# Transposed q/k/v projection and stacks filled through memory in a four-layer kernel on one core

**Profile.** How to read it: one execution, slowest core, us unless ns; L and a number is a source line. 1 busy time by engine, 2 the same in 40 slices (tenths; PEclk the granted TensorE clock), 3 DMA queues, 4 the chain that set the end, 5 groups by cost and what they waited for, 6 DMA issues and landing times.

```text
span 908.1 us, 16051 instructions
## 1 busy us (share of the span) xinstructions
PE 746.7 (82%) x5932; PEld 583.3 (64%) x5932; DVE 665.5 (73%) x1631; ACT 509.2 (56%) x929; POOL 537.5 (59%) x442
## 2 busy tenths in 40 slices
PE   4172567889989898989898989898989897977762
PEld 3151445576868686868686868686868676755452
DVE  3836485878888888888888888888888887766110
ACT  0021252738484848484849494949494847583520
POOL 3605050518585858585858586867676763545654
PEclk9575798989999999999999999999999999999866
DMA  6100214040404040403040404031212112120000
GB/s 192 46 13 0 58 24 83 1 82 2 71 25 71 25 71 25 71 25 71 24 72 24 71 25 70 26 66 30 62 34 58 27 52 32 52 32 1 13 13 12
DMA packets 112062, 39.73 MB, mean 44 GB/s; under 512 B 102440, under 2 KB 105456, under 8 KB 111984
## 3 DMA queue, kind: packets, MB, share of 16 engines
q1 hardware_dynamic: 111984, 38.71, 20.6%
HBM read 21.66 MB, written 16.78 MB: 42 GB/s over the span
## 4 chain that ended last, share of the span: by engine, by line
PE 47%; DVE 28%; ACT 15%; POOL 5%; issue 4%; DMA 1%; SPq 0%; POOLq 0%; ACTq 0%; DVEq 0%
ACT kT L808 6%; PE pA L474 6%; PE pC L682 5%; PE pB L579 5%; PE pS L601 4%; PE pC L662 4%; PE pA L492 4%; DVE nmax L1198 4%; ACT qT L808 3%; PE pA L504 3%; PE pA L460 3%; PE pS L639 3%; PE pO L617 2%; PE pA L518 2%; ACT pt L819 2%
## 5 line engine op out<-in xcount | busy, mean ns | idle before, releaser
L1332 POOL TENSOR_TENSOR rn<-ss,minus_half 128x16 f32<-128x16 f32 x64 | 188.5, 2958 | 68.5 <-DVE ss L1010 68.5
L819 ACT ACTIVATE pt<-pS 128x512 f32<-128x512 f32 x256 | 148.6, 608 | 97.9 <-PE pS L601 97.3
L1198 DVE TENSOR_REDUCE nmax<-pB 128x2 f32<-128x512 f32 x256 | 166.3, 684 | 28.4 <-PE pB L579 28.2
L1383 POOL TENSOR_TENSOR hid_lo<-hr,hid 128x512 fp32r<-128x512 f32 x64 | 92.1, 1440 | 16.3 <-ACT hid L859 16.3
L601 PE MATMUL pS<-qT,kT 98*128 98x256 bf16 x512 | 94.3, 279 | 2.5 <-DMA qT<-nmaxT 2.1
L579 PE MATMUL pB<-kT,qT 96*128 96x256 bf16 x512 | 89.2, 275 | 7.1 <-ACT kT L808 3.9
L1364 POOL TENSOR_TENSOR hsum<-hsum,hsq 128x512 f32<-128x512 f32 x48 | 61.1, 1273 | 48.7 <-ACT hsq L852 48.7
L1359 POOL TENSOR_TENSOR hr<-hr 128x512 f32<-128x512 f32 x64 | 68.9, 1077 | 23.0 <-ACT hr L840 22.1
L662 PE MATMUL pC<-x3T,w1T 128*128 128x256 f32 x256 | 71.3, 309 | 8.1 <-DVE x3T_lo L1257 4.9
L617 PE MATMUL pO<-pt,v_ext 128*32 128x256 f32 x1024 | 69.9, 391 | 4.2 <-ACT pt L819 4.2
L682 PE MATMUL pC<-w2T,hid 128*128 128x256 f32 x256 | 67.9, 301 | 1.4 <-DVE ms L1261 1.4
(11 more groups left out here) (182 smaller groups left out, 1952.0 us busy)
## 6 DMA issues: line engine op xcount, KB each, us to landing
qkv_scratch<-qkv SPq DMA_DIRECT2D x16, 768.0 KB, 3.2
pos<-qkv_scratch SPq DMA_DIRECT2D x16, 768.0 KB, 7.0
xa<-in_x SPq DMA_DIRECT2D x16, 256.0 KB, 2.8
out_y<-y SPq DMA_DIRECT2D x16, 256.0 KB, 2.0
pt<-in_wfc SPq DMA_DIRECT2D x1, 1024.0 KB, 5.7
pt<-in_wproj SPq DMA_DIRECT2D x1, 1024.0 KB, 4.7
qkv<-in_const SPq DMA_DIRECT2D x1, 512.0 KB, 3.8
x<-in_qkvT SPq DMA_DIRECT2D x2, 256.0 KB
```

Of the source, the lines that this page charges most:

```text
L819: act.activation(pt[:, (h // 4) % 2, h % 4].rearrange("p s n -> p (s n)"), pS[h % 2][:], ACT.Exp).then_inc(S["probs"], 1)
L1198: dve.tensor_reduce(nmax[:, h * SIDES:(h + 1) * SIDES], pB[h % 2][:].rearrange("p (s k) -> p s k", s=SIDES), AX.X, ALU.max, negate=True).t ...
L1332: pool.tensor_tensor(rn[:].rearrange("p s m -> p (s m)")[:, at], ss[:].rearrange("p s m -> p (s m)")[:, at], minus_half[:, at], ALU.pow).t ...
L1383: pool.tensor_tensor(hid_lo[:, 2 * g:2 * g + 2].rearrange("p c n -> p (c n)"), hr[:, g % 2, :], hid[:, 2 * g:2 * g + 2].rearrange("p c n - ...
```

**Old kernel.**

| quantity | value |
|---|---|
| time, median of two runs | 911.68 us |
| profiled execution, its own time | 909.93 us |
| profiled execution, span | 908.1 us |
| PE (TensorE) busy | 746.7 us, 82%, 5932 matmuls |
| DVE (VectorE) busy | 665.5 us, 73% |
| ACT (ScalarE) busy | 509.2 us, 56% |
| POOL (GpSimd) busy | 537.5 us, 59% |
| DMA packets, bytes | 112062, 39.73 MB |
| chain that ended last | PE 47%, DVE 28%, ACT 15%, POOL 5% |

**Reference program.**

```python
x = _layernorm(x + _L0_attn_ref(x, W_q, W_kv, W_o))
x = _layernorm(x + _L0_ffn_ref(x, ...))
# _L1_attn_ref, H = 16, L = 256, D_H = 16
qkv = jnp.einsum('bld,ed->ble', x, W_qkv)
qkv = qkv.reshape(b, 3, H, L, D_H)
Q, K, V = (qkv[:, 0], qkv[:, 1], qkv[:, 2])
scores = jnp.einsum('bhqd,bhkd->bhqk', Q, K) * D_H ** (-0.5)
attn = jax.nn.softmax(scores, axis=-1)
out = jnp.einsum('bhqk,bhkd->bhqd', attn, V)
out = out.transpose(0, 2, 1, 3).reshape(b, L, D_IN)
return jnp.einsum('bld,ed->ble', out, W_o)
# then the feed-forward layer with ternary weights and its layer norm
```

**Change tried.** The weights of the q/k/v projection become the stationary operand and tokens the moving one, so the result has features on partitions. Three copies a batch write the first bfloat16 part of q and k, and v, in the order of the heads' rows; VectorE and ScalarE form the other two parts once for q and k together. Each part goes to memory in one transfer of 64-byte runs (v: 128-byte runs), and twelve transfers a batch read the parts straight into the six row blocks of `qT` and `kT` (512-byte runs). v comes back in one transfer, is turned by four transposes and copied to `v_ext`. The steps `b_stack`, `b_stack_sb`, `b_split_q`, `b_split_k` and `b_v` are gone. The scale of the scores moves into the exponential. Preparation steps (`w_...`) stand in ORDER among the others, and the order of all engines is new.

```diff
-            def g_write(i, k):
+            def g_out(i, k, n):
+                if n == 0:
+                    sp.wait_ge(S["qkv_sb"], nth(i, PER["qkv_sb"], 3))
+                    if has(i):
+                        sp.wait_ge(S["qk_in"], before(i, PER["qk_in"]))
+                elif n == 1:
+                    sp.wait_ge(S["mid_done"], nth(i, PER["mid_done"], 1))
+                else:
+                    sp.wait_ge(S["low_done"], nth(i, PER["low_done"], 1))
+                sp.dma_start(scratch[n].rearrange("(u p n) -> p u n", p=P, n=2 * HD),
+                             flat2(qk_part[n]).rearrange("p (u n) -> p u n", n=2 * HD)).then_inc(S[PART_OUT[n]], 16)
+
+            def g_in(i, k, n):
+                sp.wait_ge(S[PART_OUT[n]], nth(i, PER[PART_OUT[n]], 16))
+                if n == 0:
+                    if has(i, 2):
+                        sp.wait_ge(S["score_ready"], before(i, PER["score_ready"], back=2))
+                for w, (dst, parts) in enumerate(((qT[k], Q_PARTS), (kT[k], K_PARTS))):
+                    for r, part in enumerate(parts):
+                        if part == n:
+                            sp.dma_start(dst[r * HD:(r + 1) * HD, :].rearrange("d (h n) -> d h n", h=HEADS),
+                                         scratch[n].rearrange("(w h d n) -> w d h n", w=2, h=HEADS, d=HD)[w]
+                                         ).then_inc(S["qk_in"], 16)
+
+            def g_v_out(i, k):
...
+                sp.dma_start(v_scratch.rearrange("(h p n) -> p h n", p=P, n=2 * HD),
+                             flat2(vT).rearrange("p (h n) -> p h n", n=2 * HD)).then_inc(S["v_out"], 16)
+
+            def g_v_in(i, k):
...
+                sp.dma_start(v_heads[:], v_scratch.rearrange("(a p n) -> p a n", p=P, n=T)).then_inc(S["v_in"], 16)
...
             def g_qkv(i, n):
...
-                for s in ((n,) if n < 2 else range(SIDES)):
-                    lo, hi = (0, 512) if n < 2 else (512, 768)
-                    at = s * D if n == 2 else 0
+                for half in range(2):
+                    cols = slice((2 * n + half) * P, (2 * n + half + 1) * P)
                     for c in range(CH):
-                        ins = three_passes(pA[1][:, at:at + hi - lo], (xgT[:, s, c, :], xgT_lo[:, s, c, :]),
-                                           w_qkv[:, c, lo:hi], w_qkv_lo[:, c, lo:hi],
-                                           first=(c == 0), last=(c == CH - 1))
+                        passes = ((w_qkv, xgT), (w_qkv_lo, xgT), (w_qkv, xgT_lo))
+                        for q, (w, part) in enumerate(passes):
+                            ins = pe.matmul(pA[1][:, half * T:(half + 1) * T], w[:, c, cols], part[:, c, :],
+                                            start=(c == 0 and q == 0), stop=(c == CH - 1 and q == 2))
...
-            def b_stack(i, g):
...
-                for u in range(8):
-                    ins = pe.transpose(pBb[g % 2][0:STACK, u * P:(u + 1) * P],
-                                       st[:, 8 * (g % 4) + u].rearrange("p a b -> p (a b)"), identb[:])
-                ins.then_inc(S["stackt_ready"], 1)
...
             def b_max(i, k, h):
                 if h == 0:
-                    pe.wait_ge(S["stackt_sb"], nth(i, PER["stackt_sb"], 8))
+                    pe.wait_ge(S["qk_in"], nth(i, PER["qk_in"], 192))
...
+            def e_vt(i, k):
+                pe.wait_ge(S["v_in"], nth(i, PER["v_in"], 16))
...
+                for s in range(SIDES):
+                    for a in range(2):
+                        ins = pe.transpose(pO[:, (2 * s + a) * P:(2 * s + a + 1) * P],
+                                           v_heads[:, a, s * P:(s + 1) * P], ident)
+                ins.then_inc(S["vt_ready"], 1)
...
             def g_qkv_sb(i, n):
...
+                cut = tokens(n)
+                bank = pA[1][:].rearrange("p (h n) -> p h n", h=2)
+                act.copy(every_third(qk_part[0], n, cut), bank[:, :, 0:cut])
+                first = 3 * cut + n - 2 * ROWS
+                act.copy(vT[:, first:first + 3 * (T - cut - 1) + 1:3, :].rearrange("p n h -> p h n"), bank[:, :, cut:]
+                         ).then_inc(S["qkv_sb"], 1)
+
+            def g_mid(i, k):
+                act.wait_ge(S["rest_done"], nth(i, PER["rest_done"], 3))
...
+                act.copy(flat2(qk_part[1]), flat2(qk_rest)
+                         ).then_inc(S["mid_done"], 1)
...
-            def b_stack_sb(i, k, g):
...
-                dst = qT[k] if g < 4 else kT[k]
-                act.copy(dst[0:STACK, (g % 4) * 1024:(g % 4 + 1) * 1024],
-                         pBb[g % 2][0:STACK, :]).then_inc(S["stackt_sb"], 1)
...
+            def g_rest(i, n):
+                dve.wait_ge(S["qkv_sb"], nth(i, PER["qkv_sb"], n + 1))
...
+                cut = tokens(n)
+                dve.tensor_tensor(every_third(qk_rest, n, cut), pA[1][:].rearrange("p (h n) -> p h n", h=2)[:, :, 0:cut],
+                                  every_third(qk_part[0], n, cut), ALU.subtract).then_inc(S["rest_done"], 1)
+
+            def g_low(i, k):
+                dve.wait_ge(S["mid_done"], nth(i, PER["mid_done"], 1))
+                dve.tensor_tensor(flat2(qk_part[2]), flat2(qk_rest),
+                                  flat2(qk_part[1]), ALU.subtract).then_inc(S["low_done"], 1)
...
             def e_out_sb(i, g):
-                dve.tensor_copy(oS[:, g, :], pO[:, (g % 2) * T:(g % 2 + 1) * T]).then_inc(S["out_sb"], 1)
+                dve.tensor_copy(oS[:, g, :].rearrange("p (s t j) -> p s t j", s=SIDES, j=BINS),
+                                pO[:, (g % 2) * T:(g % 2 + 1) * T].rearrange("p (j t s) -> p s t j", s=SIDES, j=BINS)
+                                ).then_inc(S["out_sb"], 1)
```

The order of TensorE and of the transfers' queue after (a number behind a colon moves a step by so many turns):

```diff
+    "e_score_11 w_gate:+1 e_score_12 e_out_2 e_score_13 e_score_14 w_turn_0:+1 b_max_0 e_score_15 b_max_1 "
+    "c_hid_2 b_max_2 g_x2t b_max_3 b_max_4 e_out_3 g_qkv_0 b_max_5 b_max_6 c_hid_3 b_max_7 e_outt_0 "
+    "b_max_8 g_qkv_1 b_max_9 e_outt_1 b_max_10 a_cum b_max_11 g_qkv_2 b_max_12 e_ont b_max_13 a_prt "
+    "b_max_14 b_max_15 e_wo a_attn e_vt:-1 b_maxt_t c_ms w_turn_1:+1 a_xt:-1 c_y g_x1t:-1 a_proj_0:-1 "
+    "e_score_0:-1 e_score_1:-1 g_gate:-1 e_score_2:-1 c_x3t:-1 e_score_3:-1 a_proj_1:-1 e_score_4:-1 "
+    "c_hid_0:-1 e_out_0:-1 e_score_5:-1 e_score_6:-1 c_hid_1:-1 e_score_7:-1 g_mixt:-1 e_score_8:-1 "
+    "e_out_1:-1 e_score_9:-1 e_score_10:-1 g_mix:-1 "
...
+    "w_load_fc:+2 c_store:+2 p_load:+1 g_out_0:+1 g_v_out:+1 g_out_1:+1 b_rows:+1 w_load_proj:+2 "
+    "g_in_0:+1 g_out_2:+1 g_in_1:+1 w_load:+1 g_in_2:+1 g_v_in:+1 "
```

More of the change, by code:

```diff
@@ L44 @@
 STACK = PARTS * HD
+ROWS = T
+Q_PARTS = (0, 0, 0, 1, 1, 2)
+K_PARTS = (0, 1, 2, 0, 1, 0)
+PART_OUT = ('hi_out', 'mid_out', 'low_out')
 UNITS = HEADS * SIDES
@@ L198, in mega_kernel @@
         x1T = sb("x1T", [P, SIDES, CH, P])
[L199 to L200 removed]
+        xgT = sb("xgT", [P, CH, T], F32R)
+        xgT_lo = sb("xgT_lo", [P, CH, T], F32R)
         s2 = sb("s2", [P, SIDES])
@@ L208, in mega_kernel @@
         x2 = sb("x2", [P, SIDES, D])
-        qkv = sb("qkv", [P, SIDES, 3 * D])
-        pos = sb("pos", [P, 3, UNITS * HD])
+        qk_part = [sb(f"qk_part{n}", [P, 2 * ROWS, 2], BF16) for n in range(3)]
+        qk_rest = sb("qk_rest", [P, 2 * ROWS, 2])
+        vT = sb("vT", [P, ROWS, 2])
+        v_heads = sb("v_heads", [P, 2, T])
         xb = [sb(f"xb{k}", [P, SIDES, D]) for k in range(2)]
[L214 to L217, removed]
+        prep_in = sb("prep_in", [P, HCH * D])
+        v_ext = sb("v_ext", [P, UNITS, 2 * HD])
         qT = [sb(f"qT{k}", [STACK + 2, UNITS * P], BF16) for k in range(2)]
@@ L277, in mega_kernel @@
         prep_dve = ctx.enter_context(nc.semaphore("prep_dve"))
-        prep_pe = ctx.enter_context(nc.semaphore("prep_pe"))
-        prep_ready = ctx.enter_context(nc.semaphore("prep_ready"))
+        dft_ready = ctx.enter_context(nc.semaphore("dft_ready"))
+        const_ready = ctx.enter_context(nc.semaphore("const_ready"))
+        gate_w_ready = ctx.enter_context(nc.semaphore("gate_w_ready"))
+        bias_sums = ctx.enter_context(nc.semaphore("bias_sums"))
+        bias_ready = ctx.enter_context(nc.semaphore("bias_ready"))
+        qkv_w_ready = ctx.enter_context(nc.semaphore("qkv_w_ready"))
+        tern_ready = ctx.enter_context(nc.semaphore("tern_ready"))
+        tern_turned = ctx.enter_context(nc.semaphore("tern_turned"))
         tern_used = ctx.enter_context(nc.semaphore("tern_used"))
@@ L301, in apart, with turns, turn, by_side @@
             eng.sem_inc(carrier, 1)
[L303 to L319, removed]
+        def turns(eng, steps):
+            def turn(t):
+                for entry in ORDER:
+                    name, _, shift = entry.partition(":")
+                    lag = LAG[name[0]] + int(shift or 0)
+                    if name in steps and 0 <= t - lag < BATCHES and (name[0] != "w" or t == lag):
+                        steps[name](t - lag, (t - lag) % 2)
+            for t in range(BATCHES + max(LAG.values()) + 4):
```

(132 more changed lines are left out.)

205 lines of the change are left out of this document (67 added, 138 removed), and 34 rows, old and new, of the table ORDER.

**Outcome.** The kernel now needs 2.8% more time.

The kernel after takes 936.14 us (median of 11 runs) against 909.36 us for the kernel before on the same chip (10 runs): the ratio is 1.0276, with a 95% interval of 1.0243 to 1.031. It is slower, by 25 to 27 us. The profiled execution took 932.23 us, its span is 930.1 us (before: 908.1 us).

The account below looks back on a forecast made before the run. The prediction took TensorE to bound the steady turns: 912 us, less 80 for its removed work, less 10 in the ramp, plus 25 for transfer stalls, gives about 847 us, range 805 to 925.

Parts of the forecast that it names:

- TensorE bounds the steady turns, so 5 us less work on it are 5 us less period: Steady turns: TensorE busy 41.1 of 44 us; some 5 us a batch saved there, times 16 batches, is 80 us.
- The period is near 43.5 us: Steady turns of the kernel before: the period from which some 5 us on TensorE were to go.
- ScalarE gets about half of its eight copies back, VectorE gains four passes, so no other engine becomes the bound: Each batch: ScalarE loses 7.6 us of copies, regains about half; VectorE loses thirteen small passes, net 4 us.
- The transfers stall a turn by 1 to 2 us: Between last projection and next turn's first row maximum: reads wait for writes in one queue, costing 25 us in all.
- the strongest way to the slower side: Short writes cost twice short reads, transfer chain over 35 us, each turn waits 8 us: about 960 us; slower 0.26.
- Spreading the preparation wins 10 us in the ramp: In the ramp: spreading the preparation may win another 10 us.

**Why the prediction was wrong.**

The prediction was 847 us, faster, with a range of 805 to 925; the kernel took 936.14 us against 909.36, 2.8% slower. Main cause: in the kernel after, the conversions of the projection write to every third pair of elements. ScalarE's copy of 342 elements takes 1309 ns so, and 443 ns into plain rows; with all three conversions plain the kernel takes 878.32 us, with that copy alone 898.77 us. These conversions stand in the loop of dependent steps that sets the length of a turn, and they bring a wait of TensorE behind which its clock halves. Even with plain conversions the change is worth 34 us against the 912.64 us of the kernel before, not the 65 forecast.

- **TensorE bounds the steady turns, so 5 us less work on it are 5 us less period.** This is the step that failed. TensorE was busy 94% of a turn (43.2 of 46.1 us), but its amount of work did not set the length. With the turning transposes and their copies left out of the kernel before, it took 920.51 us, not less than the 912.64 us measured beside it: TensorE waits where the transposes had been, the clock falls to 0.50 behind the wait, and another path, through VectorE's gate and splitting steps and GpSimd's roots (5.7 us in one piece), proves to be about as long. Two turns of that run in which TensorE was busy 42.0 and 40.8 us both last 46.5 us. With the splitting passes of VectorE left out too, only some 20 us came back (892.79 us), where the prediction put 80. The work itself was put a little low: a turn's 64 transposes took 4.7 us, not 4.4, since those of k took 41.0 us in all against 35.3 for q's, which were counted for both.
- **The period is near 43.5 us.** It was 46.1 us: the window of 44 us that it was read from was not a whole turn. A turn must be measured from a mark to the same mark.
- **ScalarE gets about half of its eight copies back, VectorE gains four passes, so no other engine becomes the bound.** The busy times did fall, 31.2 to 28.1 us and 39.4 to 37.4 us a turn, by 3.1 and 2.0 us where 3.8 and 4 were put. But new work was weighed by its amount, not by its place. Three times a turn a pass of the projection has to wait for two copies and a subtraction, 2.5 us in the first pass (465.43 to 467.88 us), before the bank is free. And the price of the scattered write was not asked at all: the change shows writes to every third pair, and no line that the prediction read of the kernel before had such a form. It was an unknown, and was treated as a known.
- **The transfers stall a turn by 1 to 2 us, and, in the strongest way to the slower side, by 8 us.** Both were too high for the steady turns: with three writes and twelve reads a batch left out the turn stayed at 47.7 us and the time at 934.34 us; about 3 us in the ramp were theirs. Their amount was put too low: the DMA share of a turn went from 0.24 to 0.65, and 0.56 of it, 27 us, are the parts alone, where 20 us had been reckoned with v included. What saved the turn is that more time lay ahead of the row maxima than the 20 us of TensorE work reckoned: from the first write to the last landing 29.6 us pass, and the data come just in time, at most 1.1 us early and at most 0.6 us late. So the kernel became slower, as the strongest other way had it, but by another mechanism than the one it named.
- **Spreading the preparation wins 10 us in the ramp.** The last product of the first layer comes, in the first batch, 7.8 us later (61.8 instead of 54.0 us), and at the fifth batch 6.6 us are still missing. VectorE's passes over the ternary weights, 1.2 to 2.3 us each, now stand among the first batch's own steps: the scale of the one ahead of the sums of squares (27.5 to 32.0 us), the scale and two more passes of the other between the spectra and the products (48.8 to 59.5 us).

How the loss is made up, in span: 7.8 us ahead of the first batch's last product of the first layer, 16.7 us in the fifteen turns from there to that of the last batch, 2.5 us less behind. A steady turn lost 1.7 us; the clock over the output projection alone is 1.3 us of it, an estimate from 3.05 us at 0.56 and 1.73 us at 1.00 for eight matmuls of the same shape. In a turn of 47.8 us TensorE's busy time fell only from 43.2 to 42.3 us: 4.7 us of transposes gone, four transposes for v (0.6 us) new, the output projection of the attention 3.3 us instead of 1.9, at a granted clock of 0.56, and the matmuls of the row maxima 6.3 instead of 5.5; some 1 us more is spread over smaller groups. Its idle time rose from 2.9 to 5.5 us, of which 2.0 us are one wait for a product that stands behind the last conversion. With that conversion's subtraction and that product exchanged in VectorE's order, and nothing else, the kernel took 918.06 us; a turn in which the clock did not fall then lasted 45.4 us.

What stays open: how much the new order gives by itself. With plain conversions the kernel after has turns of 43.7 us, below the 45.0 us of the old order without any stacks, so the new order seems to be the better one; no run had the new order with the old stacks. Nor did a run ask how much of the 43.7 us is owed to the transfers, which there too land just in time, from 1.1 us ahead of the row maxima to 0.8 us late.

**What to carry to other kernels.**

An engine that is 94% busy is not shown to be the bound: leave the work out that a change is to remove, and see whether the turn shortens; when dependent steps set the pace, removed work turns into waiting, and on TensorE the wait can also halve the clock of what follows (0.50 for the four microseconds looked at here). When a change rearranges data in a copy, price the scattered write before anything else: here the dearest one cost three times the plain one, and together they outweighed everything the change had removed. Put a slow conversion behind, not ahead of, the step on the same engine that another engine waits for.

**What the runs showed of the hardware.**

- A scattered write into on-chip memory is dear for ScalarE and VectorE. With pairs of rows of `[P, n, 2]` written at every third n: 342 two-byte elements on ScalarE 1309 ns against 443 (3.0 times), 170 four-byte elements 472 ns against 308 (690 ns when the slow copy stood ahead of it), 342 four-byte results on VectorE 769 ns against 504. In each pair the source is read in the same form. The Trainium skill, page "SBUF — State Buffer", section "Door 1: The DMA port swizzle", says that SBUF is accessed in lines of 16 bytes and that one can stride up to 4 float32 or 8 bfloat16 elements for free. The two-byte writes here step by 6 elements, within that limit, and cost three times as much, so the measurement goes against the rule for two-byte writes from ScalarE; the four-byte ones step by 6 elements, beyond it, and cost 1.5 times as much on either engine. Why the two-byte ones are the worse was not settled.
- Fifteen transfers of the parts a batch, at a DMA share of 0.65, did not slow any engine: busy times of a turn agree within 0.2 us with and without them (42.3 and 42.2 us on TensorE, 37.4 and 37.3 on VectorE), and the copy took 1309 and 1308 ns. This agrees with the Trainium skill, page "SBUF — State Buffer", which in its section on two separate sides says that engine ports and DMA ports cannot contend.
- The granted clock falls in the middle of a busy kernel: in the kernel after it fell about 1 us after TensorE had been idle for 2.0 us, following shorter waits, and was 0.56 over the next 3.2 us; in the kernel before without its transposes it fell behind a wait of 1.8 us and was 0.50 for the 4 us looked at. Eight matmuls of 128 x 256 took 3.05 us so, and 1.73 us at 1.00. In two kernels turns with and without such a drop stood side by side, 1.3 and 1.6 us apart.
- Transfers of 64-byte runs: 256 KB in 4096 runs landed in 6.3 us (median of 48; 4.6 us for the first of a batch, 8.7 us for the third, which is issued among the reads), where in the kernel before 768 KB in long runs, one to a partition, had taken 3.2 us.
